# Decay matrices of a chunked scan: a mask matmul replaced by an absolute value and a triangle

## The diff under test

The mask matmul (identity times a matrix of 0 and -1e30, added to the bank) is gone. ScalarE takes the absolute value of the bank into dec, and in a second pass over dec the exponential with scale -1. TensorE's banks are released by the first pass. The product of C and B is no longer copied by ScalarE but multiplied by a triangle of ones by VectorE, in VectorE's step "front". The triangle stays in on-chip memory for the whole mixer; the mask and a bf16 identity are no longer made.

```diff
 # ScalarE
                         elif step == "front":
-                            act.wait_ge(cb_done, i * NC + cc + 1)
-                            act.wait_ge(m_done, i * (NC * NQ) + cc * NQ + AHEAD)
-                            act.activation(cb[:, :], ps_l[1][:, 0:CHUNK], ACT.Copy).then_inc(cb_copied, 1)
                             act.wait_ge(ydiag_done, i * (2 * NC) + 2 * cc + AHEAD)
                         if step in ("front", "front_2"):
                             for q in quads(step):
+                                part = dec[:, 4 * q:4 * q + 4, :]
                                 act.wait_ge(l_done, i * (NC * NQ) + cc * NQ + q + 1)
-                                act.activation(dec[:, 4 * q:4 * q + 4, :], ps_l[q % 2][:, :]
-                                               .rearrange("p (h n) -> p h n", h=4), ACT.Exp).then_inc(l_exp, 1)
+                                act.activation(part, ps_l[q % 2][:, :].rearrange("p (h n) -> p h n", h=4), ACT.Abs)\
+                                   .then_inc(l_abs, 1)
+                                act.wait_ge(l_abs, i * (NC * NQ) + cc * NQ + q + 1 + AHEAD)
+                                act.activation(part, part, ACT.Exp, scale=-1.0).then_inc(l_exp, 1)
...
 # VectorE
                         elif step == "front":
 
+                            dve.wait_ge(cb_done, i * NC + cc + 1)
+                            dve.wait_ge(m_done, i * (NC * NQ) + cc * NQ + AHEAD)
+                            dve.tensor_tensor(cb[:, :], ps_l[1][:, 0:CHUNK], m.tri[:, :], ALU.mult)\
+                               .then_inc(cb_copied, 1)
                             dve.wait_ge(cb_copied, i * NC + cc + 1 + AHEAD)
...
 # TensorE
-                            pe.wait_ge(l_exp, i * (NC * NQ) + cc * NQ + AHEAD)
+                            pe.wait_ge(l_abs, i * (NC * NQ) + cc * NQ + AHEAD)
...
                                 if q == 1:
                                     pe.wait_ge(cb_copied, i * NC + cc + 1 + AHEAD)
 
-                                pe.wait_ge(l_exp, i * (NC * NQ) + max(cc * NQ + q - 1, 0) + AHEAD)
+                                pe.wait_ge(l_abs, i * (NC * NQ) + max(cc * NQ + q - 1, 0) + AHEAD)
...
                                 pe.matmul(bank[:, :], m.cs_l[cc % 2][:, :], m.cs_r[cc % 2][:, q * 512:(q + 1) * 512],
-                                          start=True, stop=False)
-                                pe.matmul(bank[:, :], m.ident_bf[:, :], m.mask[:, :], start=False, stop=True)\
-                                  .then_inc(l_done, 1)
+                                          start=True, stop=True).then_inc(l_done, 1)
...
 # the step before the scan
-        tri = p.sb("tri", [P, CHUNK])
+        tri = m.tri
...
-                dve.tensor_copy(m.mask[:, :], mask[:, :])
-                dve.tensor_copy(m.ident_bf[:, :], g.ident[:, :])
```

More of the change, by code:

```diff
@@ L1071, with mamba_steps_phase @@
 SEL_ROWS = 64 + 3 * GHM
-BIG = 1e30
-def mamba_steps_phase(nc, g, m, c_neg_a, c_tri, c_after, c_sel_r, c_sel_l, c_mask, w_dt, dt_bias):
+def mamba_steps_phase(nc, g, m, c_neg_a, c_tri, c_after, c_sel_r, c_sel_l, w_dt, dt_bias):
     with ExitStack() as st:
@@ L1090, in mamba_steps_phase @@
         sel_l = p.sb("sel_l", [SEL_ROWS, CHUNK])
-        mask = p.sb("mask", [P, 4 * CHUNK])
         v = p.sb("v", [P, TT, MH])
@@ L1133, in _ @@
                 for dst, src in ((neg_a, c_neg_a), (tri, c_tri), (after_tri, c_after), (sel_r, c_sel_r),
-                                 (sel_l, c_sel_l), (mask, c_mask)):
+                                 (sel_l, c_sel_l)):
                     sp.dma_start(dst[:, :], src).then_inc(loaded, 16)
@@ L1146, in _ @@
             def _(act):
-                act.wait_ge(loaded, 128)
+                act.wait_ge(loaded, 112)
                 act.activation(w_hi[:, :, :], w_raw[:, :, :], ACT.Copy).then_inc(w_hi_done, 1)
@@ L1301, in mamba_groups_phase @@
         l_done = s("l_done")
+        l_abs = s("l_abs")
         l_exp = s("l_exp")
@@ L1669, in run @@
                                    .then_inc(sq_done, 1)
-                for sem in (silu_done, cb_copied, l_exp):
+                for sem in (silu_done, l_abs, l_exp):
                     act.sem_inc(sem, AHEAD)
@@ L1788, in run @@
                                .then_inc(acc_done, 1)
-                for sem in (acc_done, wo_lo_done, xdt_done, m_done, y_own, ms_done, y_free, yg_done):
+                for sem in (cb_copied, acc_done, wo_lo_done, xdt_done, m_done, y_own, ms_done, y_free, yg_done):
                     dve.sem_inc(sem, AHEAD)
@@ L1918, in run @@
                             pe.wait_ge(sq_done, i * (2 * NC) + 2 * cc + 2)
-                            pe.wait_ge(l_exp, i * (NC * NQ) + (b + 1) * QT * NQ + AHEAD)
+                            pe.wait_ge(l_abs, i * (NC * NQ) + (b + 1) * QT * NQ + AHEAD)
                             pe.wait_ge(ms_done, i * NC + cc + AHEAD)
@@ L1933, in mamba_phase @@
 def mamba_phase(nc, g, w_in, conv, dt_bias, d_skip, norm_w, w_out, c_neg_a, c_tri, c_after, c_sel_r,
-                c_sel_l, c_mask):
+                c_sel_l):
     with ExitStack() as st:
@@ L1942, in mamba_phase @@
             cs_l = [p.sb(f"cs_l{i}", [SEL_ROWS, CHUNK], BF16) for i in range(2)]
-            mask = p.sb("mask", [P, 4 * CHUNK], BF16)
-            ident_bf = p.sb("ident_bf", [P, P], BF16)
-        mamba_steps_phase(nc, g, Shared, c_neg_a, c_tri, c_after, c_sel_r, c_sel_l, c_mask, w_in[0], dt_bias)
+            tri = p.sb("tri", [P, CHUNK])
+        mamba_steps_phase(nc, g, Shared, c_neg_a, c_tri, c_after, c_sel_r, c_sel_l, w_in[0], dt_bias)
         mamba_groups_phase(nc, g, Shared, w_in[1:].rearrange("(g n) p k c -> g n p k c", g=MG), conv, d_skip, norm_w, w_out)
@@ L1974, in mamba_layouts @@
         "c_sel_r": sel_r, "c_sel_l": sel_l,
-        "c_mask": np.tile(np.where(row <= col, 0.0, -BIG).astype(np.float32), (1, 4)),
     }
```

## The computation

```python
dA = dt * A                      # A = -1, -2, ..., -128 by head; dt is clipped to 0.001 .. 100
cs = jnp.cumsum(dA, axis=-1)     # within a chunk, so it falls along the chunk
seg = cs[..., :, None] - cs[..., None, :]
tri = jnp.tril(jnp.ones((L, L), dtype=bool))
Lmat = jnp.where(tri, jnp.exp(seg), 0.0)
xdt = xc * dtc[..., None]
scores = jnp.einsum('bclhn,bcshn->bchls', Cc, Bc) * Lmat
Ydiag = jnp.einsum('bchls,bcshp->bclhp', scores, xdt)
```

## Where the time went without the edit

| | |
|---|---|
| median of three executions | 3499.75 us |
| lowest, highest | 3488.73, 3499.86 us |
| span of the profiled execution | 3485.5 us |
| busy over the span: TensorE, VectorE, ScalarE, GpSimd | 91%, 54%, 43%, 26% |
| 1200 to 3250 us (the scan): TensorE, VectorE, ScalarE busy | 1921.92, 1175.16, 978.69 us |
| granted TensorE clock in that stretch | 0.96 |

### One profiled run, no edit

One profiled execution on the slowest core, in us unless ns is written; L12 is line 12 of the kernel. 1 busy time (PEld: TensorE's weight loads), 2 busy tenths in 40 slices (PEclk: granted clock), 3 DMA queues, 4 the chain that ended last, 5 costly groups with the idle time before them and its releaser, 6 DMA issues. The chain is left out here.

```text
span 3485.5 us, 50029 instructions
## 1 busy us (share of the span) xinstructions
PE 3161.4 (91%) x15852; PEld 2496.1 (72%) x15852; DVE 1876.4 (54%) x3703; ACT 1486.3 (43%) x2664; POOL 891.0 (26%) x682
## 2 busy tenths in 40 slices
PE   7999999999697499999999999999999999999957
PEld 5777877778586367777777777777777777777745
DVE  4556555555442265555556556556556555546532
ACT  4334333333351264454454454454454454544421
POOL 2111111110000042432332333332433433423310
PEclk9999999999798599999999999999999999999966
DMA  2101001000120221111111111111111111111001
GB/s 65 29 21 30 21 22 30 22 27 7 57 72 25 75 66 46 39 53 50 39 48 55 39 48 54 37 44 55 42 42 55 44 38 55 45 38 52 25 25 42
DMA packets 92098, 146.42 MB, mean 42 GB/s; under 512 B 23089, under 2 KB 23969, under 8 KB 91617
## 3 DMA queue, kind: packets, MB, share of 16 engines
q1 hardware_dynamic: 91856, 143.50, 14.1%
HBM read 136.38 MB, written 7.08 MB: 41 GB/s over the span
## 5 line engine op out<-in xcount | busy, mean ns | idle before, releaser
L1545 POOL TENSOR_TENSOR scan_w_lo<-scan_w_raw,scan_w_hi 128x512 fp32r<-128x512 f32 x288 | 399.7, 1388 | 791.9 <-ACT scan_w_hi L1600 791.9
L87 PE MATMUL scan_ps_a<-all_xnT_hi,scan_w_hi 128*128 128x512 f32 x1152 | 499.8, 434 | 46.9 <-DVE scan_cv L1697 27.1
L1697 DVE SCALAR_TENSOR_TENSOR scan_cv<-scan_ps_a,scan_conv,scan_cv 128x511 f32<-128x511 f32 (+2 forms) x480 | 359.0, 748 | 192.5 <-ACT scan_cv L1628 181.2
L88 PE MATMUL scan_ps_a<-all_xnT_lo,scan_w_hi 128*128 128x512 f32 x1152 | 458.9, 398 | 0.0
L89 PE MATMUL scan_ps_a<-all_xnT_hi,scan_w_lo 128*128 128x512 f32 x1152 | 458.1, 398 | 0.0
L1885 PEld LDWEIGHTS scan_ps_y<-scan_xdt,scan_dec 128*128 128x128 f32 x2048 | 257.2, 206 | 94.9 <-DVE scan_tmp L1732 57.4
L1885 PE MATMUL scan_ps_y<-scan_xdt,scan_dec 128*128 128x64 f32 x2048 | 268.4, 293 | 48.7 <-DVE scan_tmp L1732 26.5
L87 PEld LDWEIGHTS scan_ps_a<-all_xnT_hi,scan_w_hi 128*128 128x128 f32 x1152 | 223.7, 194 | 110.5 <-issue 55.1
L1713 DVE TENSOR_TENSOR scan_dec<-scan_dec,scan_cb 128x512 f32<-128x512 f32 x256 | 183.4, 757 | 212.7 <-ACT scan_dec L1657 211.8
L89 PEld LDWEIGHTS scan_ps_a<-all_xnT_hi,scan_w_lo 128*128 128x128 f32 x1152 | 222.0, 193 | 49.9
L88 PEld LDWEIGHTS scan_ps_a<-all_xnT_lo,scan_w_hi 128*128 128x128 f32 x1152 | 223.1, 194 | 42.4
(11 more groups left out here) (233 smaller groups left out, 7110.7 us busy)
## 6 DMA issues: line engine op xcount, KB each, us to landing
scan_w_raw<-in_m_w_in SPq DMA_DIRECT2D x288, 256.0 KB, 2.6
scan_wo_raw<-in_m_w_out SPq DMA_DIRECT2D x64, 256.0 KB, 2.7
attn_wq_raw<-in_w_qkv SPq DMA_DIRECT2D x48, 256.0 KB, 2.7
attn_wo_raw<-in_w_o SPq DMA_DIRECT2D x32, 256.0 KB, 2.8
all_acc<-in_w_gate_up SPq DMA_DIRECT2D x24, 256.0 KB, 2.7
m_cs_l<-cs_scratch SPq DMA_DIRECT2D x192, 4.0 KB
all_acc<-in_w_down SPq DMA_DIRECT2D x11, 256.0 KB, 2.7
first_x<-in_x SPq DMA_DIRECT2D x8, 256.0 KB, 4.8
```

Of the source, the lines that this page charges most:

```text
L87: pe.matmul(out, l_hi, r_hi, start=start, stop=False)
L88: pe.matmul(out, l_hi, r_lo, start=False, stop=False)
L1545: pool.tensor_tensor(w_lo[w % RING][:, :, :], w_raw[w % RAW][:, :, :], f32(w_hi[w % RING][:, :, :]), ALU.subtract).then_inc(w_lo_done, 1)
L1697: ins = dve.scalar_tensor_tensor(out=cv[n % 2][:, k:SEQ], in0=bank[:, 0:SEQ - k], scalar=conv_sb[:, n, CONV_K - 1 - k:CONV_K - k], in1=cv[ ...
```

## A guess before measuring

The prediction took TensorE to set the scan's pace, busy for 1922 of 2050 us. Its sum was 3500 - 35 (masks) + 53 (triangle wait) + 38 (later xdt) - 6 (overlap) = 3550 us, range 3510 to 3590.

## On the chip

Run time went up by 6.2%.

| | before | after |
|---|---|---|
| median (lowest to highest) | 3496.09 us (3488.73 to 3499.86, 4 executions) | 3707.38 us (3706.65 to 3718.51, 4 executions) |
| ratio after : before, 95% interval | | 1.0622 (1.0599 to 1.0646) |
| span of the profiled execution | 3485.5 us | 3705.3 us |
| granted TensorE clock, whole span | 0.944 | 0.902 |

What follows compares the result with a forecast made beforehand.

Steps and rivals of the forecast that it cites:

- 35 us free: Scan, chunk fronts: dropping 256 mask matmuls frees 28 us in second halves and 7 us in first chunks' first halves.
- 53 us lost: Scan, chunk fronts: the second decay matmul waits for VectorE's triangle, 6.6 us per group, 53 us in eight.
- its waits of a group: Fronts end later by 2.0 us, 1.25 in batch 1, about 1.15 and 0.4 in chunk 3, 0.4 each in chunk 1.
- How much later xdt comes: Four ScalarE passes instead of two, about 0.55 us each: the multiply and xdt end about 1.1 us later.
- What that delay costs: TensorE waiting for xdt: 16 x 1.1 = 18 us in first chunks, 24 x 0.85 = 20 us where a weight split follows.
- 6 us for overlap: Taken off the sum because some of the added delay falls into other waits.
- a possible gain: Rival: triangle and latency hide in existing waits, the masks' 35 us survive with some clock, about 3470 us; faster 0.1.

## Review

### Why the prediction was wrong

The main cause of the outcome is ScalarE's second pass over each decay matrix. Added alone to the kernel before, with the masks and ScalarE's copy left in place, it takes the kernel from 3494.68 to 3710.45 us; with everything changed but that pass it takes 3513.18 us, against 3707.38 us for the whole change. The pass makes VectorE's work behind it later, TensorE waits for that work ahead of its product of dec (the decay matrices times the product of C and B) and xdt, and behind these waits TensorE's clock falls: the lower of its two levels, 1.2 GHz, holds for 498 us of the scan instead of 163 us.

- **What the missing masks and the moved triangle are worth** (35 us free, 53 us lost, so 18 us slower). With the second pass left out and these two parts in, the kernel was 18.5 us slower. That the sums meet is in part luck. The forecast adds its waits of a group up to 6.6 us, but 2.0, 1.25, 1.15 and three times 0.4 give 5.6 us, so by its own terms 45 us are lost and the sum is 10 us slower. And only 5 of the 18.5 us arose where it put them, at the decay matmuls, where 57 us of waiting for the triangle stood against some 56 us of mask matmuls saved. The saving was rightly counted by the 0.22 us from one start to the next, not by the records' 0.38 us.
- **How much later xdt comes** (about 1.1 us, by two more passes of 0.55 us). This held: in a chunk followed through both traces, xdt ends 1.2 us later, counted from the first of the passes. The four passes take 2.41 us where two took 1.09 us.
- **What that delay costs: the step that failed** (38 us less 6 us for overlap). It was charged in the first chunk of a batch and where a weight split follows, 40 of 64 chunks, and taken to be hidden elsewhere; and a wait was taken to cost its own length. Neither held. TensorE's idle time before the product of dec and xdt rose from 48.7 to 137.6 us, and it rose in all eight chunks of a group, by 0.9 to 1.7 us each on average. And the matmuls behind the waits became slower: the granted clock of the scan fell from 0.96 to 0.89, and the state matmuls behind the product, which wait for nothing, went from 670 to 958 ns. In place of 32 us the second pass cost 3707.38 - 3513.18 = 194 us. In the scan's windows of these two kernels TensorE is idle for 256 instead of 197 us, 59 us more, and busy for 2114 instead of 1973 us with the same matmuls, 141 us more.
- **That the clock is a cost of its own** was missing from the sum; it appeared only as a possible gain. With six unused matmuls put ahead of each wait for xdt, 1.4 us of work, the kernel went from 3707.38 to 3607.93 us and the scan's clock from 0.89 to 0.95. In the chunk followed, product and state matmuls ran at 1.00 before; after, behind waits of 0.94 and 0.58 us, a window over the second half of the product and the state matmuls shows 0.74. The Trainium skill, "TensorE: Matmul & The Clock Gate", section "HAM oscillation — how this bites in real kernels", describes a pattern of this kind: waits between bursts of matmuls put the engine back to the lower clock, and the next burst starts slow. The trace agrees in that the lower clock follows the waits, and differs in two points: its waits are shorter than the DMA waits described there, and the burst does not start slow, as the first half of the product took 2.00 us in both kernels and the clock fell in the second.
- **That the three parts add up.** They do not. Beside the second pass the masks, put back, cost 13 us instead of 35. ScalarE's copy, put back in place of the triangle, gained nothing (3724.71 us, 17 us more). With this copy the missing masks even cost 14 us (3710.45 with them, 3724.71 without), at 555 instead of 450 us of lower clock; why is open.

A second pass did not cost a second table load: the exponential's line shows 64 of them, 82.1 us, before and after, and the absolute value's line none. The Trainium skill, "ScalarE: Activation LUTs", section "Table sets: the hidden batching unit", says that cheap functions such as abs stand in every set; the trace agrees.

### What to carry to other kernels

An engine that is busy for 94% of a stage can still be the wrong one to relieve: before taking 0.9 us of matmuls (four masks of 0.22 us) out of a chunk, follow the chain that hands it its next operand, and see how much slack it has. Here it had about 0.3 us in the chunk followed, so of an xdt that came 1.4 us later, counted from the projection ahead of it, 1.0 us came through. A wait on TensorE is to be charged with its own length and with the slower matmuls that can follow it; look at the granted clock of the stretch behind it. Passes that depend on each other are added up at full length, as a chain: the four here lasted 0.60, 0.63, 0.58 and 0.63 us and took 2.41 us.

### What was not expected of the hardware

Waits of about a microsecond were followed by the lower clock here: it held for 498 us of the scan instead of 163 us, with 124 us more of idle time. Not each of them was: in the chunk just ahead of the one followed, the product waited 1.13 and 0.58 us too, and the granted clock of the kernel after stayed at 1.00 from 2164 to 2176 us. Matmuls that compute nothing of use can make a kernel faster: 64 x 6 of them took 99 us off. And VectorE's addition into y, where it runs into GpSimd's multiply xdd, ends 0.55 us behind the end of that multiply, in 32 of 32 such cases in each kernel, however much earlier it began.
